# Folding a 784-point spectral transform twice, with two weight mixes moved, in a four-layer image kernel

## The diff under test

- Tokens are taken in four groups of up to 197. As before a token and its mirror are added and subtracted (now into `pairs`); then the two halves of each are added and subtracted again (four `tensor_tensor`, into `folds`). One fold serves the even frequencies, the other the odd. The forward transform is again 16 matmuls, of 197 or 196 columns.
- Frequencies are stored as evens, then odds. The inverse makes the sum over the even and that over the odd frequencies for 197 tokens: 8 matmuls of 197 columns. ScalarE moves the odd sum, VectorE makes sum and difference (`unfold`, two operations of 197 columns for each part), and then adds them to the residual in two operations of 392 elements for each part.
- The second `odd_k` move of ScalarE stands before `silu_conv((0, 1, 2))`, ahead of `rest(20)`.
- `route(1)` (mixing the depthwise taps of the next image) stands earlier on ScalarE and VectorE; `mix_projections()` moves on VectorE from ahead of the fold to the start of the next pass.
- ScalarE evicts `U` in one operation for each part, not two.

```diff
-        hE = big[0:FT, h_at:h_at + NFT * FH].rearrange("p (j c) -> p j c", j=NFT)
-        hO = big[0:FT, h_at + NFT * FH:h_at + 2 * NFT * FH].rearrange("p (j c) -> p j c", j=NFT)
+        folds = big[0:FT, h_at:h_at + 4 * 2 * FH].rearrange("p (s c) -> p s c", s=4)
+        pairs = sb("pairs", [FT, 2, 2, 2 * FH])
...
+        def sides(a):
+
+            a = halves(a)
+            return a[:, :, 0:NQT], a[:, :, HALF - 1:NQT - 1:-1]
...
-                            pe.wait_ge(ready["folded"], at["folded"] + 2)
                             for half_c, p in enumerate((PC, PB)):
-                                for part, folded in enumerate((hE, hO)):
-                                    for j in range(NFT):
-                                        m = pe.matmul(p[0:C, part, 0:NF], folded[:, j, half_c * C:(half_c + 1) * C],
-                                                      cst["dft"][:, j, part * NF:(part + 1) * NF],
-                                                      start=(j == 0), stop=(j == NFT - 1))
-                                    m.then_inc(ready["spectrum"], 1)
+                                for q in range(4):
+                                    part, k0, kn = q // 2, q % 2 * NEV, NEV - q % 2
+                                    if half_c == 0:
+                                        pe.wait_ge(ready["folded"], at["folded"] + q + 2 + q // 2)
+                                    for j in (0, 1):
+                                        m = pe.matmul(p[0:C, part, k0:k0 + kn], folds[:, q, j * FH + half_c * C:j * FH + half_c * C + C],
+                                                      cst["dft"][:, j, part * NF + k0:part * NF + k0 + kn],
+                                                      start=(j == 0), stop=(j == 1))
+                                    if q % 2:
+                                        m.then_inc(ready["spectrum"], 1)
...
-                            pe.wait_ge(ready["U"], at["U"] + 4 - 2 * part)
+                            pe.wait_ge(ready["U"], at["U"] + 2 - part)
                             for j in js:
-                                fn = min(FT, NF - j * FT)
-                                m = pe.matmul(PB[0:C, part, 0:NF], U[0:fn, part * NFT + j, :], cst["idft"][0:fn, part * NFT + j, :],
-                                              start=(j == 0), stop=(j == NFT - 1))
+                                fn = FTILES[j][1]
+                                m = pe.matmul(PB[0:C, part, j // 2 * NEV:(j // 2 + 1) * NEV], U[0:fn, part * NFT + j, :],
+                                              cst["idft"][0:fn, part * NFT + j, :], start=(j % 2 == 0), stop=(j % 2 == 1))
...
@@ ScalarE
                         keep("C", (6,))
+                        route(1)
                         rest(7)
...
                             A(hA[:].rearrange("p (b j) c -> p b (j c)", b=2), PC[0:FT, :, 0:2 * FH], ACT.Relu).then_inc(ready["hA"], 1)
-                        route(1)
                         rest(11)
...
                             act.wait_ge(ready["inverse"], at["inverse"] + 1)
-                            A(odd, PB[0:C, 1, 0:NF], ACT.Identity, scale=bnf[:, 0, 0:1]).then_inc(ready["odd"], 1)
+                            A(odd_k[1], PB[0:C, 1, NEV:2 * NEV], ACT.Identity, scale=bnf[:, 0, 0:1]).then_inc(ready["odd_k"], 1)
                         keep("E", (2, 1, 3))
                         rest(15)
                         rest(16)
                         rest(17)
                         rest(18)
+                        if b:
+                            act.wait_ge(ready["inverse"], at["inverse"] + 2)
+                            A(odd_k[0], PB[0:C, 0, NEV:2 * NEV], ACT.Identity, scale=bnf[:, 0, 0:1]).then_inc(ready["odd_k"], 1)
                         silu_conv((0, 1, 2))
...
@@ VectorE
+                        mix_projections()
                         excite()
                         scale_projections()
...
-                            dve.tensor_copy(normed[:, 1], PB[0:C, 1, HALF - 1::-1]).then_inc(ready["fn_normed"], 1)
-                        mix_projections()
+                            dve.tensor_copy(xl[0:C, 2:4, 1:NEV], PB[0:C, 1, 0:HALF].rearrange("p (g t) -> p g t", g=2)[:, :, ::-1])\
+                               .then_inc(ready["fn_normed"], 1)
+                        route(1)
                         rest(10)
...
-                            for folded, op in ((hE, ALU.add), (hO, ALU.subtract)):
-                                dve.scalar_tensor_tensor(folded.rearrange("p (b j) c -> p b (j c)", b=2), PB[0:FT, :, 0:2 * FH], 0.0,
+                            for kind, op in enumerate((ALU.add, ALU.subtract)):
+                                dve.scalar_tensor_tensor(pairs[:, kind], PB[0:FT, :, 0:2 * FH], 0.0,
                                                          hA[:].rearrange("p (b j) c -> p b (j c)", b=2), ALU.max, op)\
                                    .then_inc(ready["folded"], 1)
-                        route(1)
+                                dve.wait_ge(ready["folded"], at["folded"] + 3 * kind + 1)
+                                for q, op in enumerate((ALU.add, ALU.subtract)):
+                                    dve.tensor_tensor(folds[:, 2 * kind + q], pairs[:, kind, 0], pairs[:, kind, 1], op)\
+                                       .then_inc(ready["folded"], 1)
...
+                        def unfold(part):
+
+                            dve.wait_ge(ready["inverse"], at["inverse"] + 2 - part)
+                            dve.wait_ge(ready["odd_k"], at["odd_k"] + 2 - part)
+                            for low, op in enumerate((ALU.add, ALU.subtract)):
+                                m = dve.scalar_tensor_tensor(unfolded[part][:, low], PB[0:C, part, 0:NEV], bnf[:, 0, 0:1], odd_k[part],
+                                                             ALU.mult, op)
+                            m.then_inc(ready["sides"], 1)
+                            dve.wait_ge(ready["sides"], at["sides"] + 4 - 3 * part)
...
-                            dve.wait_ge(ready["odd"], at["odd"] + 1)
-                            mirror = slice(T - 1, T // 2, -1)
-                            dve.tensor_tensor(fwd, enh[:, 0:NF], odd, ALU.add).then_inc(ready["sides"], 1)
-                            dve.tensor_tensor(bwd, enh[:, mirror], odd[:, 1:NF - 1], ALU.subtract).then_inc(ready["sides"], 1)
+                            unfold(1)
+                            for out_t, enh_t, stack, op in zip(sides(ln_t[:]), sides(enh[:]), (unfolded[1][:, :, 0:NQT], unfolded[1][:, ::-1, 1:NEV]),
+                                                               (ALU.add, ALU.subtract)):
+                                dve.tensor_tensor(out_t, enh_t, stack, op).then_inc(ready["sides"], 1)
...
-                            dve.scalar_tensor_tensor(xh[:, 0:NF], PB[0:C, 0, 0:NF], bnf[:, 0, 0:1], fwd, ALU.mult, ALU.add)\
-                               .then_inc(ready["attn_out"], 1)
-                            dve.wait_ge(ready["sides"], at["sides"] + 2)
-                            dve.scalar_tensor_tensor(xh[:, mirror], PB[0:C, 0, 1:NF - 1], bnf[:, 0, 0:1], bwd,
-                                                     ALU.mult, ALU.add).then_inc(ready["attn_out"], 1)
+                            dve.wait_ge(ready["sides"], at["sides"] + 3)
+                            unfold(0)
+                            for out_t, side, stack in zip(sides(xh[:]), sides(ln_t[:]), (unfolded[0][:, :, 0:NQT], unfolded[0][:, ::-1, 1:NEV])):
+                                dve.tensor_tensor(out_t, side, stack, ALU.add).then_inc(ready["attn_out"], 1)
```

More of the change, by code:

```diff
@@ L52 @@
 KT = HALF // 4
+NQT = HALF // 2
+NEV = NQT + 1
+FTILES = ((0, 99), (99, 98), (197, 99), (296, 97))
 QH = 4 * C
@@ L136, in build @@
         ln_t = sb("ln_t", [C, T])
-        xl = sb("xl", [C + 1, 2, HALF + NFT * FT - NF + 2])
+        xl = sb("xl", [C + 1, 4, 2 * FT])
         vT = sb("vT", [TT, NT, C])
@@ L175, in build @@
         ex = v[:]
-        odd = v[:, 0:NF]
-        fwd = ln_t[:, 0:NF]
-        bwd = ln_t[:, NF:T]
+        unfolded = (rn_room[0:C, 0:2 * NEV].rearrange("p (s t) -> p s t", s=2), v[:, 0:2 * NEV].rearrange("p (s t) -> p s t", s=2))
+        odd_k = (rn_room[0:C, 2 * NEV:3 * NEV], v[:, 2 * NEV:3 * NEV])
         U = sq_room[0:FT, 0:2 * NFT * C].rearrange("p (k c) -> p k c", k=2 * NFT)
@@ L200, in build @@
         afull = sb("afull", [C + 1, C])
-        assert xl.shape[2] - 1 == NFT * FT
-        normed = xl[0:C, :, 0:HALF]
         def halves(a):
             return a.rearrange("p (b t) -> p b t", b=2)
+        def sides(a):
+            a = halves(a)
+            return a[:, :, 0:NQT], a[:, :, HALF - 1:NQT - 1:-1]
         def pair(p, rows=C):
@@ L229, in _ @@
                 steps = 0
-                for tile, value in ((h1p[:], 0.0), (h1x[:], 0.0), (kernp[:], 0.0), (xl[:], 0.0), (xl[C:C + 1, :, 0:HALF], 1.0), (xl2[C:C + 1, :], 1.0), (xt2[:, :, C:C + 1], 1.0)):
```

(77 more changed lines are left out.)

## The computation

```python
rw = softmax(router(x.mean(axis=(2, 3))))          # per image, 4 experts
kernels = einsum('be,ehij->bhij', rw, dw_w)        # depthwise 5x5 taps
...
wpw = jnp.einsum('be,eoc->boc', rw, pw_w)          # projection weights
...
h = jax.nn.relu(_bn(jnp.einsum('bnc,hc->bnh', x, w1)))      # n = 784 tokens, h = 192
X = jnp.fft.fft(h, axis=1, norm='ortho')
xr = jax.nn.relu(X.real * rd - X.imag * idg + rb)
xi = jax.nn.relu(X.imag * rd + X.real * idg + ib)
y = jnp.fft.ifft(xr + 1j * xi, axis=1, norm='ortho').real
o = _bn(jnp.einsum('bnh,ch->bnc', y, w2))                    # 96 channels
t = t + o
```

## Baseline

| what | value |
|---|---|
| time, median of 3 runs | 7378.57 us (7372.95 to 7382.24) |
| the profiled execution's own time | 7378.01 us |
| its span | 7376.2 us |
| TensorE matmul (PE) busy | 6766.0 us, 92% |
| VectorE (DVE) busy | 4458.1 us, 60% |
| ScalarE (ACT) busy | 3630.4 us, 49% |
| GpSimd (POOL) busy | 2508.4 us, 34% |
| mean granted TensorE clock | 0.979 |
| forward transform into PB (L782) | 348.7 us busy, 1024 records |
| VectorE idle ahead of L1129 (waits for L528, early in the pass) | 572.8 us, 64 times |

### Its profile

The page is one execution under the profiler, slowest core; times in us unless marked ns, Lnnn a source line. Parts: engine busy times, 40 slices in busy tenths (PEclk is TensorE's granted clock), DMA queues, the critical chain, the costliest instruction groups (busy, mean ns, idle before and its releaser), DMA issues. The chain is left out here.

```text
span 7376.2 us, 129015 instructions
## 1 busy us (share of the span) xinstructions
PE 6766.0 (92%) x47744; PEld 4381.2 (59%) x47744; DVE 4458.1 (60%) x13541; ACT 3630.4 (49%) x8589; POOL 2508.4 (34%) x2575
## 2 busy tenths in 40 slices
PE   4899999999999999999999999999999999999996
PEld 3556665665656656566666656666566566566663
DVE  1566666665666656566666656656566566566664
ACT  2444554554455455445545544554554455455443
POOL 3333333333333333333333323333333333333330
PEclk9999999999999999999999999999999999999997
DMA  4233233232232232232332332323322322323320
GB/s 98 50 63 70 47 69 67 50 69 55 59 71 55 59 71 55 59 71 46 69 69 48 69 60 56 70 56 60 69 55 59 70 55 62 70 47 68 70 44 5
DMA packets 767417, 444.96 MB, mean 60 GB/s; under 512 B 375793, under 2 KB 753923, under 8 KB 766556
## 3 DMA queue, kind: packets, MB, share of 16 engines
q1 hardware_dynamic: 766754, 436.36, 29.4%
HBM read 25.01 MB, written 19.27 MB: 6 GB/s over the span
## 5 line engine op out<-in xcount | busy, mean ns | idle before, releaser
L1434 POOL TENSOR_TENSOR wmat<-c_diag,kerg 128x320 f32<-128x320 f32 x2304 | 2161.1, 965 | 3243.7 <-PE PA L477 2157.8
L477 PE MATMUL PA<-hR,wmat 128*64 128x196 f32 x23040 | 2254.0, 341 | 57.0 <-DMA hR<-h1p 34.0
L477 PEld LDWEIGHTS PA<-hR,wmat 128*64 128x64 f32 x23040 | 1586.3, 139 | 683.1 <-issue 344.9
L853 ACT ACTIVATE accR<-PA 128x392 f32<-128x392 f32 x576 | 287.0, 498 | 1109.1 <-PE PA L477 1095.6
L539 PE MATMUL PB<-accC,wps 128*96 128x448 f32 (+3 forms) x1280 | 466.6, 505 | 1.2 <-DVE wps L1135 1.2
L506 PE MATMUL PA<-xcur,c_exp_w 96*128 96x392 f32 x1024 | 419.7, 523 | 15.4 <-ACT h1p L862 1.3
L862 ACT ACTIVATE h1p<-PA,bn 128x392 f32<-128x392 f32 x512 | 343.0, 678 | 140.0 <-PE PA L506 140.0
L815 PE MATMUL PB<-c_idft,sq 99*96 99x393 f32 (+1 forms) x1024 | 382.0, 495 | 0.0
L1309 DVE TENSOR_TENSOR big<-PC,c_mask 112x308 f32<-112x308 f32 (+2 forms) x448 | 201.4, 449 | 291.6 <-PE PC L683 287.7
L782 PE MATMUL PC<-c_dft,big 99*96 99x393 f32 x1024 | 355.1, 499 | 2.0 <-DVE big L1367 2.0
L1129 DVE TENSOR_TENSOR sg<-PB,c_se_b 128x5 f32<-128x5 f32 x64 | 10.5, 165 | 572.8 <-PE PB L528 572.8
(11 more groups left out here) (221 smaller groups left out, 11361.0 us busy)
## 6 DMA issues: line engine op xcount, KB each, us to landing
hR<-h1p SPq DMA_DIRECT2D x1024, 212.0 KB, 4.6
accC<-accR SPq DMA_DIRECT2D x512, 196.0 KB, 3.4
hR<-h1x SPq DMA_DIRECT2D x512, 53.0 KB, 4.1
kerg<-kernp SPq DMA_DIRECT2D x512, 50.0 KB, 2.4
xcur<-in_x SPq DMA_DIRECT2D x64, 294.0 KB, 3.6
out_dram<-xw SPq DMA_DIRECT2D x64, 294.0 KB, 2.6
accC<-accR SPq DMA_DIRECT2D x128, 98.0 KB, 2.6
c_dft<-in_dft SPq DMA_DIRECT2D x1, 1215.8 KB
```

The costliest lines, as they stand in the source:

```text
L477: ins = pe.matmul(PA[64 * t:64 * t + 64, bank("C", q), p % 2 * CW:(p % 2 + 1) * CW], wmat[:, p % WSLOTS, t, dx].rearrange("p c r -> p (c r ...
L853: A(accR[:, n % ASLOTS, :], src, ACT.Identity).then_inc(ready["kept"], 1)
L1434: m = gp.tensor_tensor(wmat[:, p % WSLOTS, t], cst["diag"][:].unsqueeze(1).unsqueeze(3).to_broadcast([128, K5, GC, ROUT]), taps.unsqueeze( ...
```

## Expected

TensorE, busy for 92% of the span, was taken to bound the kernel. Per image 4.5 + 0.8 - 0.35 = 4.95 us, times 64 about 315 us, gave near 7063; with allowance for misfits 7070 us, range 7025 to 7140.

## Timing with the edit

Faster: a run takes 2.6% less time than it did.

The changed kernel takes 7188.59 us (median of 4 runs, 7184.07 to 7194.61) beside 7378.86 us: a ratio of 0.9743, 95% interval 0.9727 to 0.9760, so 2.6% faster. The prediction was 7070 us, range 7025 to 7140. Of the 308 us that it promised, 190 came.

The account below looks back on a forecast made before the run.

Parts of the forecast that it names:

- Shorter transforms: TensorE's forward and inverse transforms: records with halved columns take 0.18 us instead of 0.34, freeing about 8 us per image, partly kept.
- The wait inside the fold: Before the sine part of the forward transform: TensorE waits about 0.6 us for VectorE's last fold.
- The freed matmul time: TensorE's transforms: halved columns free about 5.4 us per image forward and 2.7 us inverse.
- The projections come 4.5 us earlier: Behind the spectral mix: VectorE's second mix starts near 3486.5, not 3491.0, and TensorE's projections come 4.5 us earlier.
- the moved projection mix: On VectorE: the moved mix of 2.7 us falls into idle time, as do the unfolding adds.
- Inverse, new ScalarE move and tail: After the projections: sine inverse keeps about 0.8 of 1.4 us, cosine inverse gives nothing, ScalarE's new move costs 0.35 us.
- the wait for ScalarE's eviction `y`: TensorE already waits 1 us per pass for this eviction; ScalarE's new move ahead of it costs 0.35 us.

## Review

### Why the prediction missed, and by which step

The main cause of the measured outcome: the change saves about 5 us in each of 64 passes (111.96 to 106.88 us, with GpSimd out of the way; the second fold without the two moves saves 4.8 us), and 2.2 us of it are lost again, because the earlier tap mixing and the shorter transform together bring GpSimd's matrix building and VectorE's last spectral mixes to the same time. With GpSimd alone held back until those mixes were done, the kernel took 7053.7 us in place of 7188.59 us, against 7378.86 us before.

- **Shorter transforms, right.** The prediction took 0.34 us for a record of 393 columns and 0.18 us for a halved one, and 4.5 us per pass from the forward transform, since VectorE's fold and mix follow the shorter matmuls closely. In the kernel with GpSimd held the stage from forward transform to projections went from 13.83 to 9.13 us, 4.7 us. The wait inside the fold was there too, though shorter: the sine folds end 1.9 us behind the cosine folds, and TensorE waits 0.17 us for them where 0.6 us was forecast. The freed matmul time was given as 5.4 us forward and 2.7 us inverse; the prediction's own 0.34 and 0.18 us make it 5.1 and 2.6 us, which is what the trace with GpSimd held has. The forecast does not rest on that split.
- **The projections come 4.5 us earlier, since VectorE's two mixes of 3.2 us each follow the earlier spectrum back to back, and TensorE arrives at the same moment: the step that failed.** The sum took the mixing operations at the durations of the kernel before, 3.2 us for six, though the change moved what runs beside them. The last mix operation has both inputs in SBUF; its median rose from 558 to 1230 ns while GpSimd built matrices, and operations with an input in PSUM stayed at 0.61 us. The pairs took 1.76 and 2.24 us instead of 1.03 us each, so the mixes came up to 1.9 us late, and TensorE, which had waited 3.1 us in 49 passes, waited 75.9 us in 50. In the place of 4.5 us, the stage from forward transform to projections became 3.4 us shorter (13.83 to 10.40 us). The Trainium skill has the rule on the page "SBUF — State Buffer", section "SBUF: two separate sides" (a whole operation of one engine shuts out the other on the port they share); the traces agree, and GpSimd too is slower for it, 6.51 against 5.30 us for six matrices.
- **The move of the tap mixing stands in no term.** The prediction placed the moved projection mix in VectorE's idle time and said nothing of the moved tap mixing, nor of what its result releases: a transfer that lands 5 us earlier in the pass, and behind it 5.3 us of GpSimd work that nobody needs before the next pass. The moves were no loss in themselves: on the kernel before they saved 17 us, and with both put back and the fold kept the kernel took 7079.98 us, 26 us more than with the moves and GpSimd held.
- **The clock was left out.** The mean granted clock went from 0.979 to 0.967. In the changed kernel TensorE ran 3.0 us per pass at half clock in projections and inverse, right after the wait, all of it in 28 of 55 passes; before, and with GpSimd held, none there. Of the 2.20 us per pass between the changed kernel and the one with GpSimd held, 1.27 us stand in the stage of the wait and 2.14 us in projections and inverse, where the half clock and a second wait of 0.5 us lie; 1.14 us come back at the start of the pass, which has 1.07 us of half clock in place of 3.83 us. With VectorE delayed by idle additions instead, and a first wait as long (1.46 us), half clock appeared in that place in 12 of 55 passes, 1.3 us per pass, and the kernel took 7145.09 us. So a longer wait can bring a lower clock behind it; why in some passes and not in others of the same waits stays open.
- **Inverse, new ScalarE move and tail, right in sum.** Forecast: 0.8 us kept from the sine part's inverse, nothing from the cosine part's, 0.35 us lost to ScalarE's new move, 0.45 us net. With GpSimd held, the inverse took 1.31 us less and the expansion and tail 0.73 us more, 0.58 us net; the wait for ScalarE's eviction `y` rose from 1.0 to 1.3 us, as forecast.

The forecast of 7070 us is 16 us above what the kernel does once GpSimd is held (7053.7 us). The error of 118.6 us (7188.59 - 7070) is thus the 134.9 us of the collision, with its wait and clock, less those 16 us.

### What to carry to other kernels

When a change moves an early step, follow its result to every engine that waits for it, and ask what each will then run beside. Work that nobody needs before the next pass may still do harm by when it starts; holding it behind the critical operations with one wait gained 134.9 us here. In these traces the VectorE operations with two SBUF inputs were the ones that lost time beside GpSimd, and those with a PSUM input were not; where a chain of them ends at a wait of TensorE, look at their duration in the trace of after first.

### What was unexpected of the hardware

In this kernel waits of TensorE far shorter than the half-clock stretches behind them were enough. Waits of about 1.5 us ahead of the projections and 0.5 us soon after, in a stage that had run without a gap, were followed by projections and inverse at 0.50 of the clock (1.2 GHz) in 28 of 55 passes, and by full clock in the other 27, whose two waits were as long (1.50 and 0.50 us in the mean, against 1.56 and 0.48 us). With waits of 1.46 and 0.3 us it was 12 of 55 passes, and with a wait of 0.90 us in the same place, in the kernel with both weight mixes put back, none. Which passes lose the clock is thus not told by the length of the waits alone, and the runs do not show what decides it.

Nor did saving the wait save all of the half clock: with GpSimd held it went from 3.03 to 0 us in this stage and from 1.07 to 3.83 us per pass at the start of the pass, behind the tail in which TensorE waits for the feed-forward chain. What the clock costs is thus not read from the mean granted clock (0.967 in the changed kernel, 0.968 with GpSimd held, 135 us apart), but stage by stage.
